# A two-layer adaLN/FFN kernel on one core: the first tile of layer 0 rearranged ahead of the recurrence

## Chip, cores and metric

One NeuronCore of one Trainium2 chip runs the whole kernel as one program. The metric is the device time of one execution in microseconds (us). The engines are named as in the profile: PE is TensorE (PEld its weight loads), DVE is VectorE, ACT is ScalarE, POOL is GpSimd, SP is SyncE, which issues most transfers.

## What is computed

`x` is 4 x 256 x 256 (batch, position, feature). Two layers are added to it, one after the other:

```python
mask = top_k_mask(fside * cond * softmax(x) / sqrt(256), diagonal out, k=2560)      # per batch, 256 x 256 of 0/1
gate = q_act(mask) @ q_w(w_gate).T ; up = q_act(mask) @ q_w(w_up).T                  # MX block quantization, blocks of 32
x = x + q_act(silu(gate) * up) @ q_w(w_down).T                                       # layer 0

# layer 1: a GRU over the 256 positions, its input being the new x, its first state cond
r = sigmoid(i_r + h_r) ; z = sigmoid(i_z + h_z) ; n = tanh(i_n + r * h_n) ; h = (1 - z) * n + z * h
x = x + bit_ffn(h)                                                                   # int8/ternary FFN with RMS norm
```

The 256 steps of the GRU follow one another. Its input part `i = x @ W_ih + b` needs layer 0's result for the same positions.

## The kernel before

The order on every engine is written out by hand, one instruction stream per engine, tied by semaphores. There are four stages.

1. Up to about 133 us: loads, softmax and sort keys, quantization of layer 0's weights, and a search in 2 x 16 passes for the threshold of each batch (`search`, L1050).
2. From there to about 167 us, the stretch that the change touches. DVE takes the final mask: `gt` (above the threshold), `eq` (equal to it), `rank` (a running count of the ties, written over `klo`), `left` (how many ties are still wanted), `tie` (written over `hit`) and `sel`. `ties(j)` and `select(j)` (L1112, L1126) do this for position half j: half 0 feeds tiles 0 to 3, half 1 tiles 4 to 7. PE transposes `sel` into PSUM (`mask_transpose`, L736), and ACT copies it to `selT` (`mask_copy`, L524).
   Tile 0 (32 positions x 4 batches = 128 rows) of layer 0 then runs with nothing of the recurrence beside it: gate and up products in two halves of 512 columns (L752), sigmoid (ACT L562), two multiplications and a block maximum (DVE L1179, L1185, L1189), block exponent and its reciprocal `mr` (L1193 to L1199), scaling to fp8 `y8` (POOL, `ffn0_scale`, L392), clamping `yc` (DVE L1205), scaling back `iq` (POOL, `ffn0_dequant`, L401), eight transposes (L778), copies to `iqT` (ACT L566), the down product (L789), and the sum with x in `x1buf` (DVE L1208). The GRU's input products are twelve 128 x 128 fp32 products (L810, two matmul records each); their results go through ACT (L552) and DVE (L1217) to the gates' banks and to `gin`.
   In the same stretch lie the recurrent weights (`whs`, its f16 part `whi` by ACT L654 and the rest `wlo` by DVE L1336), the sums of |w| of the second FFN (`weight_sum`, ACT L522), their mean (PE L962, DVE L1339), and the constant part `gin` by POOL (`n_bias`, L375).
3. From 167 to about 581 us: eight blocks of 32 GRU steps. A step is 48 small products on PE (L907), two sigmoids and a tanh on ACT (L617, L619, L621), and on DVE the scans `npre` (L1311) and `hpart` (L1316) with four more small instructions. Behind `npre` and behind the last of them is one slot each, a "mid" slot and an end slot, in which DVE does work of the next tile of layer 0 or of layer 1's FFN for the block before. PE and ACT have such work as well. Slot numbers `at` are 2u for the mid slot and 2u + 1 for the end slot of step u.
4. The last block's FFN, to the end.

PSUM has eight banks: `psA` (two), `psB` (two), `pk` (four: r gates, z gates, n gates, a row of state).

Of the kernel before, what the change touches and what calls it, by code (L numbers as in the profile page):

```python
# [17 lines left out]
P = 128  # L18
# [7 lines left out]
def adaln_ffn_d2(  # L26
# [29 lines left out]
    with ExitStack() as ctx:  # L56
# [237 lines left out]
        mask_bank = [pk[0], psB_bank[1]]  # L294
# [43 lines left out]
        def _(pool):  # L338
# [113 lines left out]
            pool_block(-1, True, False)  # L452
# [10 lines left out]
        def _(act):  # L463
# [72 lines left out]
            def act_gi(u, nblk, npar):  # L536

                if u in GI_ACT:
# [13 lines left out]
                    nc.scalar.activation(dst, gi_bank[j % 2][:, P * (j // 2):P * (j // 2 + 1)].rearrange("p (b u) -> p b u", b=B),  # L552
# [93 lines left out]
            for u in range(STEPS):  # L646
                act_ffn0(u, 0)
                if u in (8, 9, 10):
                    weight_sum(u - 8)
                act_gi(u, 0, 0)  # L650
                if u == 6:

                    act.wait_ge(whs_ok, 1)
                    nc.scalar.copy(whi[:, :, :], whs[:, :, :]).then_inc(whi_ok, 1)  # L654
# [17 lines left out]
        def _(pe):  # L672
# [82 lines left out]
            def pe_ffn0(u, tile, ffn1):  # L755
# [156 lines left out]
            def pe_step(t, par, u, nblk):  # L912
# [33 lines left out]
            for u in range(STEPS):  # L946
                pe_ffn0(u, 0, False)
                if u == 1:
                    pe.wait_ge(zpad_ok, 1)
                    accumulate(0)  # L950
                if u == 3:
                    pe.wait_ge(w0t_ok, 12)
                    accumulate(1)
                if u == 17:
                    pe.wait_ge(rank_ok, 2 * B)
                    pe.wait_ge(left_ok, 1)
                    nc.tensor.matmul(pk[2][:, B:2 * B], onesh[:, :], last[0], start=True, stop=False)
                    nc.tensor.matmul(pk[2][:, B:2 * B], lowerh[:, :], last[1], start=False, stop=True).then_inc(pref_ps, 1)
# [423 lines left out]
```

## Time and profile before

| what | value |
|---|---|
| time, median of 3 runs (lowest to highest) | 605.57 us (604.98 to 606.2) |
| the profiled execution: its time | 605.58 us |
| its span in the trace | 603.9 us |
| busy: PE, DVE, ACT, POOL | 462.8, 458.3, 308.4, 94.7 us |
| the stretch from the end of the search to the first state of the GRU | 133.2 to 169.1 us |

The profiled execution took what the median shows, and 1.7 us of it lie outside the span. Times in the trace count from the start of the span. Each engine works through its list in order, so an instruction starts when its engine is free and its semaphores have been reached. In a row of the timeline, the bracket tells how long the engine stood idle before it and who ended that.

### The profile page before, as it was taken

How to read it: one execution, taken by the hardware profiler on the slowest of the kernel's cores; microseconds unless marked ns; L12 is line 12 of the kernel's file. 1: busy time of each engine (PE TensorE's matmuls, PEld its weight loads, DVE VectorE, ACT ScalarE, POOL GpSimd, SP SyncE). 2: the span in 40 equal slices, each digit the busy share in tenths (PEclk: the TensorE clock that was granted, in tenths of full speed). 3: DMA queues.
4: the chain of work that ended last, by engine and by line, in shares of the span. 5: the costliest groups of instructions: out<-in, count | busy, mean ns of one | idle time of the engine just before them, and what ended most of it. 6: DMA issues, size and time to landing. Idle time of an engine off the chain costs nothing.

```text
span 603.9 us, 24300 instructions
## 1 busy us (share of the span) xinstructions
PE 462.8 (77%) x9741; PEld 369.7 (61%) x9741; DVE 458.3 (76%) x2311; ACT 308.4 (51%) x1573; POOL 94.7 (16%) x232
## 2 busy tenths in 40 slices
PE   2000466664587999999999999999999999978762
PEld 2000344443466987886787788688778768866641
DVE  4999999998868768757866875885786687567543
ACT  4149766655445635554554464455456346535423
POOL 3050000000403001500410230050041024002002
PEclk9555556556555555555555555555555555555555
DMA  8404200000000000000000000000000000000000
GB/s 290 163 1 134 76 2 1 2 1 1 1 3 3 3 3 4 3 4 11 4 4 11 4 4 3 12 4 4 12 3 4 11 4 4 3 12 2 4 10 9
DMA packets 8329, 12.58 MB, mean 21 GB/s; under 512 B 764, under 2 KB 6936, under 8 KB 8216
## 3 DMA queue, kind: packets, MB, share of 16 engines
q1 hardware_dynamic: 8072, 10.50, 5.1%
q8 instruction: 76, 1.25, 0.9%
q10 hardware_dynamic: 144, 0.52, 0.4%
q14 instruction: 37, 0.30, 0.2%
HBM read 9.98 MB, written 1.05 MB: 18 GB/s over the span
## 4 chain that ended last, share of the span: by engine, by line
PE 59%; DVE 25%; ACT 10%; issue 4%; DMA 1%; POOL 1%; SPq 1%; ACTq 0%; DVEq 0%; POOLq 0%
PE pk L907 37%; PE psA L810 7%; PE psA L752 7%; DVE hit L1056 6%; DVE hpart L1316 3%; ACT w_d L489 2%; ACT wq L489 2%; DVE sg L1070 2%; PE psB L789 2%; PE psB L867 1%; DVE low L1063 1%; ACT rrow L617 1%; ACT zrow L619 1%; DVE pk L1311 1%; PE psB L778 1%
## 5 line engine op out<-in xcount | busy, mean ns | idle before, releaser
L907 PE MATMUL pk<-hpart,whi 128*128 128x4 f16 (+1 forms) x5120 | 226.9, 167 | 0.0
L907 PE MATMUL pk<-hpart,wlo 128*128 128x4 f16 x3072 | 186.8, 168 | 23.7 <-DVE hpart L1316 18.3
L907 PEld LDWEIGHTS pk<-hpart,wlo 128*128 128x128 f16 x3072 | 142.5, 105 | 91.9 <-DVE hpart L1316 88.9
L907 PEld LDWEIGHTS pk<-hpart,whi 128*128 128x128 f16 x5120 | 195.8, 103 | 0.0
L617 ACT ACTIVATE rrow<-pk 128x8 f32<-128x8 f32 x256 | 46.0, 180 | 138.5 <-PE pk L907 136.8
L1311 DVE TENSOR_TENSOR_SCAN pk<-rrow,pk 128x24 f32<-128x24 f32 x256 | 54.2, 212 | 70.5 <-ACT rrow L617 58.5
L619 ACT ACTIVATE zrow<-pk 128x8 f32<-128x8 f32 x256 | 46.2, 181 | 63.1 <-PE pk L907 63.1
L682 PE MATMUL psA<-onesb,hit 128*128 128x1 bf16 x512 | 33.7, 170 | 58.1 <-DVE hit L1056 54.6
L1316 DVE TENSOR_TENSOR_SCAN hpart<-zrow,pk 128x24 f16<-128x24 f32 x256 | 52.0, 203 | 31.7 <-ACT pk L621 31.1
L810 PE MATMUL psA<-x1buf,wih 128*128 128x128 f32 x192 | 65.0, 450 | 1.1 <-DVE pk L1217 1.0
L682 PEld LDWEIGHTS psA<-onesb,hit 128*128 128x128 bf16 x512 | 23.5, 107 | 64.5 <-issue 51.3
L1321 DVE TENSOR_TENSOR hpart<-pk,hpart 128x8 f16<-128x8 f32 x256 | 44.2, 173 | 8.9
L624 ACT COPY pk<-gin 128x24 f32<-128x24 f32 x256 | 48.8, 191 | 0.5 <-PE pk L893 0.5
L810 PEld LDWEIGHTS psA<-x1buf,wih 128*128 128x128 f32 x192 | 47.7, 312 | 1.6 <-DVE pk L1217 1.2
L1318 DVE TENSOR_TENSOR_SCAN pk<-zrow,pk 128x24 f32<-128x24 f32 x256 | 47.5, 186 | 0.0
L1056 DVE TENSOR_SCALAR hit<-khi,low,sg 128x512 bf16<-128x512 int16 x128 | 46.5, 406 | 0.1
L621 ACT ACTIVATE pk<-pk 128x8 f32<-128x8 f32 x256 | 45.3, 177 | 0.2 <-DVE pk L1311 0.2
L1322 DVE TENSOR_SCALAR pk<-pk 128x8 f32<-128x8 f32 x256 | 42.2, 165 | 0.0
L1323 DVE COPY bigS<-pk 128x8 f32<-128x8 f32 x256 | 39.6, 155 | 0.0
L752 PE MATMUL psA<-wq,hqT 128*128 128x256 bf16 x128 | 34.7, 407 | 0.8 <-ACT hqT L577 0.5
L415 POOL TENSOR_TENSOR c_g<-c_inv,wmean 128x1 f32<-128x1 f32 x8 | 1.5, 190 | 203.1 <-DVE c_inv L1247 203.1
L686 PE MATMUL psB<-cnt_sb,onesh 128*128 128x2 f16 x66 | 12.3, 187 | 18.0 <-ACT cnt_sb L498 18.0
(227 smaller groups left out, 768.4 us busy)
## 6 DMA issues: line engine op xcount, KB each, us to landing
w_g<-in_L_ffn_w_gate_dram SPq DMA_DIRECT2D x2, 1024.0 KB, 6.1
w_u<-in_L_ffn_w_up_dram SPq DMA_DIRECT2D x2, 1024.0 KB, 7.4
w_d<-in_L_ffn_w_down_dram SPq DMA_DIRECT2D x2, 1024.0 KB, 8.0
xs<-in_x_dram SPq DMA_DIRECT2D x4, 256.0 KB, 6.5
out_dram<-res SPq DMA_DIRECT2D x32, 32.0 KB, 1.6
whh<-in_L_cond_W_hh_dram SPq DMA_DIRECT2D x1, 768.0 KB, 9.7
wih<-in_L_cond_W_ih_dram SPq DMA_DIRECT2D x1, 768.0 KB, 10.9
cond_bc<-in_cond_dram ACTq DMA_DIRECT2D x1, 512.0 KB, 5.2
```

What stands on the lines that cost most here:

```text
L617: nc.scalar.activation(rrow[:, :, 2], ps_r[:, gate_cols(par, u)], ACT.Sigmoid, scale=inv_s).then_inc(r_ok, 1)
L619: nc.scalar.activation(zrow[:, :, 2], ps_z[:, gate_cols(par, u)], ACT.Sigmoid, scale=neg_s).then_inc(z_ok, 1)
L621: nc.scalar.activation(hrow[:, u % 2, :, 0], npre[:, :, 2], ACT.Tanh, scale=inv_s).then_inc(tanh_ok, 1)
L624: nc.scalar.copy(ps_n[:, 0:3 * GC], gin[:, par, u].rearrange("p g e -> p (g e)")).then_inc(ncopy_ok, 1)
L682: mm = nc.tensor.matmul(psA_bank[g][:, b % 2:b % 2 + 1], masks_of[masks][:, b, c * P:(c + 1) * P], onesb[:, 0:1], start=(c == 0), stop=(c ...
L752: return nc.tensor.matmul(ps[:, 256 * sub:256 * sub + 256], lhsT, wT[:, c, 512 * half + 256 * sub:512 * half + 256 * sub + 256], start=(c ...
L810: mm = nc.tensor.matmul(gi_bank[j % 2][:, P * (j // 2):P * (j // 2 + 1)], wih[:, c, m * P:(m + 1) * P], x1buf[:, npar, c, :], start=(c == ...
L907: mm = nc.tensor.matmul(o, lhsT, rhs, start=False, stop=(last is not None and k == KC - 1), skip_group_check=True)
L1056: v.tensor_scalar(hit[:, b, :], keys[:, b, :], low[s][:, b:b + 1], sg[s][:, b:b + 1], ALU.subtract, ALU.is_ge).then_inc(hit_ok, 1)
L1311: v.tensor_tensor_scan(flat(npre[:, :, :]), flat(rrow[:, :, :]), ps_n[:, 0:3 * GC], 0.0, ALU.mult, ALU.add).then_inc(npre_ok, 1)
L1316: v.tensor_tensor_scan(flat(part[:, 0, :, :]), flat(zrow[:, :, :]), flat(hold), 0.0, ALU.mult, ALU.add).then_inc(hhi_ok, 1)
L1318: v.tensor_tensor_scan(flat(hnew), flat(zrow[:, :, :]), flat(hold), 0.0, ALU.mult, ALU.add).then_inc(h32_ok, 1)
```

## The change

All of it lies in stage 2 and in the first block of stage 3.

- **POOL's part of tile 0.** `pool_block(-1)` goes; DVE does the two small scalings, the two `y8`, and the two `iq` itself, in line with its own work. POOL's second `n_bias` then follows the first at once.
- **Two more banks.** The second 512 columns of gate and up of tile 0 go to `psB` instead of waiting for `psA`; all 16 products are in one row on PE. The down product goes to `psA`, in two parts, four chunks of both columns first. The six GRU input results go to three banks (`gi_at`).
- **The mask copy.** The two column halves of `selT` lie in two banks, `pk[0]` and `pk[2]`; ACT copies one, DVE the other.
- **Low recurrent weights.** `wlo` moves from behind `select(1)` to just behind `iq`.
- **Weight sums and means.** Two of the three `weight_sum` go ahead of the mask copy on ACT; the mean's product goes among the GRU input products, and so does the one that clears the n gates' bank (`accumulate_n`).
- **Ties of half 1.** `ties(1)` (`eq` and four `ranks`) goes behind `x1buf`; `room`, `tied` and `select` of half 1 go to slots 0 to 4, 8 and 30 of block 0. PE's two products with `rank` go right before the first step, into `psB`.
- PE's wait for all four of ACT's gate results moves from the front of the first step to its z products.

```diff
+        mask_bank = [[pk[0], pk[2]], [psB_bank[1], psB_bank[1]]]
+        def gi_at(nblk, j):
+            if nblk:
+                return gi_bank[j % 2][:, P * (j // 2):P * (j // 2 + 1)]
+            return (psA_bank[1], psA_bank[0], psB_bank[0])[j % 3][:, P * (j // 3):P * (j // 3 + 1)]
+
+        SEL1 = {0: "left", 1: 0, 2: 1, 3: 2, 4: 3, 8: (0, 1), 30: (2, 3)}
...
             n_bias(0)
-            pool_block(-1, True, False)
             n_bias(1)
...
-            for c in range(KC):
-                mask_copy(0, c)
+            weight_sum(0)
+            weight_sum(1)
+            mask_copy(0, 0)
...
+            act_ffn0(14, 0)
+            act_ffn0(15, 0)
+            act_gi(21, 0, 0)
+            act_gi(23, 0, 0)
             act.wait_ge(ginit, 3)
             act.wait_ge(gi_ok, 2)
             act.wait_ge(acc_ok, 3)
             n_share(0, 0)
+            act_gi(28, 0, 0)
+            act_gi(30, 0, 0)
...
+            for q in range(16):
+                up = q // 4 % 2
+                mm = gate_up(q, (psA_bank, psB_bank)[q // 8][up], selT[:, q % 2, 0, :], w0uT if up else w0gT)
...
+            for part in range(2):
+                pe.wait_ge(iqT_ok, part + 1)
+                for hc in range(KC):
+                    for c in range(4 * part, 4 * part + 4):
+                        mm = nc.tensor.matmul(psA_bank[hc][:, 0:P], w0dT[:, c, hc * P:(hc + 1) * P], iqT[:, c, :],
+                                              start=(c == 0), stop=(c == IC - 1))
...
+            dve.wait_ge(selT_ps, 1)
+            v.tensor_copy(mask_sb(0, 1), mask_ps(0, 1)).then_inc(selT_ok, 1)
             dve.wait_ge(gsc_ok, 1)
             v.tensor_scalar(flat(whs[:, :, :]), flat(whh[:, :, :]), gsc[:, 0:1], None, ALU.mult).then_inc(whs_ok, 1)
...
+            for half in range(2):
+                sl, bl = slice(512 * half, 512 * half + 512), slice(16 * half, 16 * half + 16)
+                v.tensor_tensor(blocks(y8[:, sl]), blocks(inter[:, sl]), over_blocks(mrs[:, bl]), ALU.mult,
+                                saturate=False).then_inc(y8_ok, 1)
+            for at in (23, 24):
+                dve_ffn0(at // 2, at % 2 == 0, 0, 0)
...
+            def dve_select(u, mid):
+                what = SEL1.get(2 * u + (not mid))
+                if what == "left":
+                    room(1)
+                elif isinstance(what, int):
+                    tied(1, what)
+                elif what:
+                    for b in what:
+                        select(1, b)
```

DVE from the reciprocal `mr` (the last `RECIPROCAL` of tile 0's exponents) to the GRU. Names: `klo` holds `rank`, `hit` holds `tie`, `y` is `y8`, `whh` is `whs`, `bigA` is the intermediate of tile 0. Before:

```order
L1199 RECIPROCAL mr<-ms 128x32 [waits ms_ok]
L1205 TENSOR_SCALAR yc<-y 128x512 [waits y8_ok,const0] x2
L1115 TENSOR_SCALAR eq<-bigS,thr 128x256 x4
L1119 SCALAR_TENSOR_TENSOR klo<-onesb,eq 128x256 [waits eq_ok] x4
L1208 TENSOR_TENSOR x1buf<-psB,bigE 128x256 [waits x1_ps]
L1131 TENSOR_TENSOR left<-need,pk 128x4 [waits pref_ps,need_ok]
L1135 SCALAR_TENSOR_TENSOR hit<-klo,left,eq 128x256 [waits left_ok,rank_ok]
L1135 SCALAR_TENSOR_TENSOR hit<-klo,left,eq 128x256 x3
L1139 TENSOR_TENSOR sel<-hit,gt 128x256 [waits tie_ok] x4
L1336 TENSOR_TENSOR wlo<-whh,whi 128x1536 [waits whi_ok]
L1217 TENSOR_SCALAR pk<-psA,gs,biasS 128x4x32 [waits acc_ok,gi_ps] x2
```

and after:

```order
L1245 RECIPROCAL mr<-ms 128x32 [waits ms_ok]
L1387 TENSOR_SCALAR ms<-ms 128x32 [waits ms_ok]
L1389 TENSOR_SCALAR mrs<-mr 128x32 [waits mr_ok]
L1393 TENSOR_TENSOR y<-bigA,mrs 128x512 [waits mrs_ok]
L1393 TENSOR_TENSOR y<-bigA,mrs 128x512
L1251 TENSOR_SCALAR yc<-y 128x512 [waits y8_ok,const0] x2
L1401 TENSOR_TENSOR iq<-yc,ms 128x512 [waits yc_ok,ms16_ok]
L1401 TENSOR_TENSOR iq<-yc,ms 128x512 [waits yc_ok]
L1403 TENSOR_TENSOR wlo<-whh,whi 128x1536 [waits whi_ok]
L1405 TENSOR_SCALAR pk<-h0s 128x8 [waits w0t_ok]
L1406 COPY pk<-h0s 128x8
L1408 TENSOR_TENSOR x1buf<-psA,bigE 128x256 [waits x1_ps]
```

The `y` and `iq` have come to DVE, `wlo` stands ahead of `x1buf`, and `eq`, `klo`, `hit` and `sel` of half 1 have gone from ahead of it.

PE between the last input products of the GRU and its first step. Before:

```order
L810 MATMUL psA<-x1buf,wih 128x128 [waits gid_ok]
L810 MATMUL psA<-x1buf,wih 128x128
L962 MATMUL pk<-wsum,meanf 128x3 [waits left_ok,wsum_ok]
L893 MATMUL pk<-onesb,selT 128x24 [waits wmean_ok]
L907 MATMUL pk<-hpart,wlo 128x4 [waits wlo_ok,hhi_ok,gi_ok,gid_ok]
```

and after:

```order
L828 MATMUL psA<-x1buf,wih 128x128 [waits gi_ok]
L828 MATMUL psA<-x1buf,wih 128x128
L828 MATMUL psB<-x1buf,wih 128x128 [waits gid_ok]
L828 MATMUL psB<-x1buf,wih 128x128
L995 MATMUL psB<-klo,onesh 128x4 [waits rank_ok]
L996 MATMUL psB<-klo,lowerh 128x4
L925 MATMUL pk<-hpart,wlo 128x4 [waits hhi_ok,wlo_ok,gid_ok]
```

The mean's product and the clearing one have gone up among the input products; the two products with `rank` stand between them and the first step.

DVE in the first step of block 0, after:

```order
L1368 SCALAR_TENSOR_TENSOR pk<-rrow,pk 128x24 [waits r_ok,n_ps,lnw_in,grow_ok]
L1163 TENSOR_TENSOR left<-need,psB 128x4 [waits pref_ps,need_ok]
L1373 SCALAR_TENSOR_TENSOR hpart<-zrow,pk 128x24 [waits tanh_ok]
L1375 SCALAR_TENSOR_TENSOR pk<-zrow,pk 128x24
L1378 TENSOR_TENSOR hpart<-pk,hpart 128x8 [waits h32_ok]
L1379 TENSOR_SCALAR pk<-pk 128x8
L1380 COPY bigS<-pk 128x8
L1169 SCALAR_TENSOR_TENSOR hit<-klo,left,eq 128x256 [waits left_ok,rank_ok]
```

`left` and the first `hit` of half 1 stand in the mid slot and the end slot, which were empty there.

## Rows read from the trace of the kernel before

**Rows 1.** The page: the chain that ended last, its shares of the span by line.

```profile
PE pk L907 37%; PE psA L810 7%; PE psA L752 7%; DVE hit L1056 6%; DVE hpart L1316 3%; ACT w_d L489 2%; ACT wq L489 2%; DVE sg L1070 2%; PE psB L789 2%; PE psB L867 1%; DVE low L1063 1%; ACT rrow L617 1%; ACT zrow L619 1%; DVE pk L1311 1%; PE psB L778 1%
```

**Rows 2.** Chain that ended last, 130 to 170 us: start us, us, what.

```profile
150.23 1.51 issue
```

**Rows 3.** Timeline of DVE, 130 to 171 us: start, busy, what, [idle before, releaser].

```profile
134.77 1.14 DVE L1115 TENSOR_SCALAR eq<-bigS,thr 128x256 bf16<-128x256 f32 x4
...
144.77 0.75 DVE L1179 TENSOR_TENSOR bigA<-sig,psA 128x256 f32<-128x256 f32 x2
...
147.33 0.75 DVE L1179 TENSOR_TENSOR bigA<-sig,psA 128x256 f32<-128x256 f32 x2 [0.43 <-ACT sig L562]
...
154.84 3.01 DVE L1115 TENSOR_SCALAR eq<-bigS,thr 128x256 bf16<-128x256 f32 x4
...
160.25 0.39 DVE L1208 TENSOR_TENSOR x1buf<-psB,bigE 128x256 f32<-128x256 f32 x1
...
160.97 1.67 DVE L1135 SCALAR_TENSOR_TENSOR hit<-klo,left,eq 128x256 bf16<-128x256 f16 x4
162.56 0.89 DVE L1139 TENSOR_TENSOR sel<-hit,gt 128x256 bf16<-128x256 bf16 x4
163.37 1.75 DVE L1336 TENSOR_TENSOR wlo<-whh,whi 128x1536 f16<-128x1536 f32 x1
...
169.07 0.20 DVE L1316 TENSOR_TENSOR_SCAN hpart<-zrow,pk 128x24 f16<-128x24 f32 x1 [0.23 <-ACT pk L621]
```

**Rows 4.** Timeline of ACT, the same stretch.

```profile
141.88 1.07 ACT L526 COPY selT<-pk 128x512 bf16<-128x512 bf16 x2 [4.65 <-PE pk L739]
```

**Rows 5.** Timeline of POOL, the same stretch.

```profile
155.07 2.10 POOL L401 TENSOR_TENSOR iq<-yc,ms 128x512 bf16<-128x512 bf16 x2 [0.77 <-DVE yc L1205]
...
157.60 1.09 POOL L380 COPY gin<-biasS 128x128 f32<-128x128 f32 x2
```

**Rows 6.** Timeline of PE, the same stretch.

```profile
141.63 1.06 PE L698 MATMUL pk<-identb,wq 128*128 128x128 bf16 x8
143.09 1.01 PE L752 MATMUL psA<-w0gT,selT 128*128 128x256 bf16 x4 [0.40 <-ACT selT L526]
...
158.51 1.46 PE L789 MATMUL psB<-iqT,w0dT 128*128 128x128 bf16 x12 [0.25 <-ACT iqT L566]
...
160.70 3.78 PE L810 MATMUL psA<-x1buf,wih 128*128 128x128 f32 x16
165.50 1.16 PE L810 MATMUL psA<-x1buf,wih 128*128 128x128 f32 x8 [1.02 <-DVE pk L1217]
...
169.34 0.27 PE L907 MATMUL pk<-hpart,wlo 128*128 128x4 f16 x4
```

**Rows 7.** A stretch: length, busy of PE, PEld, DVE, ACT, POOL, then PEclk (granted clock).

```profile
164.00:165.00 1.00, 0.48 (x4) 0.29 (x3) 1.00 (x1) 0.00 (x0) 0.00 (x0) 0.97 0.00 0
```

**Rows 8.** Instructions of single lines: min/median/max ns, first and last start us.

```profile
L1102 DVE TENSOR_TENSOR bigS<-bigA,klo x4: 684/685/686, 97.9 to 99.8; 128x512 f32<-128x512 f32 x4
L1232 DVE TENSOR_SCALAR wq<-psA x5: 411/416/425, 188.3 to 195.7; 128x512 bf16<-128x512 bf16 x5
L522 ACT ACTIVATE cond_bc<-w_g x1: 1912/1912/1912, 148.6 to 148.6; 128x2048 bf16<-128x2048 f32 x1
L1205 DVE TENSOR_SCALAR yc<-y x16: 413/416/1182, 153.4 to 499.0; 128x512 bf16<-128x512 fp8e4 x16
L1119 DVE TENSOR_TENSOR_SCAN klo<-onesb,eq x8: 657/668/764, 135.8 to 159.7; 128x256 f16<-128x256 bf16 x8
```

**Rows 9.** Timeline of DVE in block 0, 170.5 to 174.5 us.

```profile
170.67 0.20 DVE L1316 TENSOR_TENSOR_SCAN hpart<-zrow,pk 128x24 f16<-128x24 f32 x1 [0.28 <-ACT pk L621]
...
173.36 0.21 DVE L1311 TENSOR_TENSOR_SCAN pk<-rrow,pk 128x24 f32<-128x24 f32 x1
173.48 0.41 DVE L1179 TENSOR_TENSOR bigA<-sig,psA 128x256 f32<-128x256 f32 x1
173.86 0.20 DVE L1316 TENSOR_TENSOR_SCAN hpart<-zrow,pk 128x24 f16<-128x24 f32 x1
```

More of the change, by code:

```diff
@@ L644, in act_block @@
                         act_w1(u)
[L646 to L654, printed above, removed]
+            for half in range(2):
+                act.wait_ge(g0_ps, half + 1)
+                nc.scalar.activation((sig0, sig)[half][:, :], (psA_bank, psB_bank)[half][0], ACT.Sigmoid).then_inc(sig0_ok, 1)
+            act.wait_ge(whs_ok, 1)
+            nc.scalar.copy(whi[:, :, :], whs[:, :, :]).then_inc(whi_ok, 1)
+            weight_sum(2)
             act.wait_ge(gsi_ok, 2)
@@ L945, in _ @@
             pe.wait_ge(wih_in, 16)
[L946 to L958, printed above, removed]
-                pe_gi(u, 0, 0)
@@ new lines, in _ @@
+            for u in range(GI_FIRST, GI_FIRST + 12):
+                pe_gi(u, 0, 0)
+                if u == GI_FIRST + 3:
+                    pe.wait_ge(wsum_ok, 3)
+                    nc.tensor.matmul(pk[2][:, 16:19], meanf[:, :], wsum[:, :], start=True, stop=True).then_inc(wtot_ps, 1)
+                if u == GI_FIRST + 7:
+                    pe.wait_ge(wmean_ok, 1)
+                    accumulate_n()
+            pe.wait_ge(rank_ok, 2 * B)
+            nc.tensor.matmul(psB_bank[1][:, 0:B], onesh[:, :], last[0], start=True, stop=False)
@@ L965, in _ @@
+            nc.tensor.matmul(psB_bank[1][:, 0:B], lowerh[:, :], last[1], start=False, stop=True).then_inc(pref_ps, 1)
             pe.wait_ge(gid_ok, 2)
-            pe.wait_ge(gi_ok, 4)
             pe.wait_ge(wlo_ok, 1)
@@ L1178, in dve_ffn0 @@
                     dve.wait_ge(sig0_ok, tile * 2 + (q // 2 + 1))
-                    v.tensor_tensor(inter[:, 256 * q:256 * q + 256], sig0[:, sl], psA_bank[0][:, sl], ALU.mult).then_inc(gs0_ok, 1)
+                    if not tile and q > 1:
+                        v.tensor_tensor(inter[:, 256 * q:256 * q + 256], sig[:, sl], psB_bank[0][:, sl], ALU.mult).then_inc(gs0_ok, 1)
+                    else:
+                        v.tensor_tensor(inter[:, 256 * q:256 * q + 256], sig0[:, sl], psA_bank[0][:, sl], ALU.mult).then_inc(gs0_ok, 1)
                 if at in (7, 9, 14, 15):
@@ L1184, in dve_ffn0 @@
                     dve.wait_ge(u0_ps, tile * 2 + (q // 2 + 1))
-                    v.tensor_tensor(inter[:, sq4], inter[:, sq4], psA_bank[1][:, sl], ALU.mult).then_inc(inter_ok, 1)
+                    up = psB_bank[1] if not tile and q > 1 else psA_bank[1]
+                    v.tensor_tensor(inter[:, sq4], inter[:, sq4], up[:, sl], ALU.mult).then_inc(inter_ok, 1)
                 if at in (10, 11, 16, 17):
@@ L1300, in dve_slot @@
                 elif isinstance(blk, int) and blk == 0:
+                    dve_select(u, mid)
                     dve_w1(u, mid)
@@ L1344, in _ @@
             v.tensor_copy(first[:, :, 2], h0s[:, :]).then_inc(grow_ok, 1)
+            dve.wait_ge(x1_ps, 2)
+            v.tensor_tensor(x1buf[:, 0, :, :], psA[:, :].rearrange("p (c n) -> p c n", c=KC)[:, :, 0:P],
+                            xT[:, :, 0, :], ALU.add).then_inc(x1_ok, 1)
+            ties(1)
+            ranks(1, 0)
+            dve.wait_ge(wtot_ps, 1)
+            v.tensor_scalar(wmean[:, :], pk[2][:, 16:19], 1e-5, None, ALU.max).then_inc(wmean_ok, 1)
+            ranks(1, 1)
+            dve_ffn0(24, True, 0, 0)
+            dve.wait_ge(wmean_ok, 1)
+            v.reciprocal(wsc[:, :], wmean[:, :]).then_inc(wsc_ok, 1)
+            ranks(1, 2)
+            dve_ffn0(26, True, 0, 0)
+            ranks(1, 3)
             dve.wait_ge(grow_ok, 6)
```

111 lines of the change are left out of this document (66 added, 45 removed).

## Prediction

> **What bounds the kernel.** I read the page first. The chain that ended last spends 37% of the span in the recurrence's small products (L907), more than in any other line [rows 1]. The change leaves the steps as they are, but for a few DVE instructions in block 0. So the question is when the recurrence starts, and I use one milestone: the start of the first `hpart` scan, 169.07 us [rows 3]. Whatever moves it moves the end by as much, as long as the steps keep their length.
>
> Next I read the chain in the stretch before it, and then the timelines. Layer 0's tile 0 goes from engine to engine there, with one engine at work at a time. Three things stand out. Between `mr` (ends 150.23, where the wait begins) and `iq` (ends 157.17) DVE and POOL hand over to one another three times, and 1.51 us of this is POOL not starting although `mr` is there [rows 2, 5]. While POOL does `iq`, DVE needs 3.01 us for four `eq` that took 1.14 us at 134.77 [rows 3, 5]. After `x1buf`, DVE does four `hit`, four `sel` and `wlo` (160.97 to 165.12), and PE stands for 1.02 us until DVE has emptied a bank [rows 3, 6].
>
> **The walk through the stretch, part by part.** Each milestone is given before and after. The work up to the transposed mask (141.85) is the same.
>
> Mask copy. ACT needs 1.07 us for two halves, so about 0.54 each [rows 4]. A DVE copy of 512 bf16 columns out of PSUM takes 0.42 [rows 8]. Both halves are there at 142.45, but PE has eight `w_d` transposes queued ahead until 142.69 [rows 6]. The gate products start at 142.7 instead of 143.09. The two weight sums ahead on ACT cost nothing: each is 1.91 and 0.2 for its readout [rows 8], 4.2 together, and ACT stood idle for 4.65 there [rows 4]. The cover left is 0.4 us; if it were gone, ACT's half of the copy would come late by the excess.
>
> Gate, up and two more banks. With the sum of 16 + 4 products in one row, ACT's second sigmoid comes about 0.9 us earlier. That gains the 0.43 for which DVE waited at 147.33 [rows 3]. But DVE pays 0.42 for its mask copy, ahead of `whs` (141.87) and all that follows up to the first multiplication at 144.77. So **the two extra banks and the mask copy cancel**: 144.77 + 0.42 = 145.2, then twice 2.13 (from 144.77 to 0.43 before 147.33) and 0.8 for the exponents (what is left from 147.33 + 2.13 to 150.23) give `mr` at 150.3; before it was 150.23. What becomes late behind the removed wait is DVE itself.
>
> `mr` to `iq`. DVE does two small scalings in turn (0.2 each by their spacing), then two `y8` and two `iq`, 512 elements with two inputs. The nearest row is an fp32 one of 512 elements, 0.685 busy, the four starting every 0.64 [rows 8]. The two `yc` take 0.41 each when POOL is quiet, the 1.18 being the one beside POOL's `y8` [rows 8]. Sum: 0.4 + 4 x 0.64 + 2 x 0.41 = 3.8, less the overlap of neighbours, 3.7, so `iq` is done at 154.0 instead of 157.17: **3.2 us gained**. No row shows DVE writing fp8. The lower bound is the rate of a two-input instruction on 16-bit data, as `sel` has it: four of 256 in 0.89, so 0.4 for 512, which is 1 us less in all. The upper bound is POOL's own 1.05 each [rows 5], 1.6 more. I take 0.64, since one input of each is fp32.
>
> `iq` to `x1buf`. Transposes and the ACT copy are as before, 1.3 from 157.17 to 158.5, when the next product starts. Of the down products, 8 instead of 12 remain behind the second copy, 12 taking 1.46 [rows 6], so about 1.05. `x1buf` no longer stands behind the last `rank` scan: products end at 159.97, it starts at 160.25 [rows 3, 6]. It takes 0.39. Sum with two handovers of 0.05: 2.85, so 156.8 instead of 160.64. `wlo` (1.75) and two small ones fit in DVE's wait, 154.0 to 155.9, and cost nothing; had the down product been faster by 0.4, they would be on the path.
>
> Input products. The 24 records took 3.78 for 16, a wait of 1.02, and 1.16 for 8 [rows 6]. The wait goes, with the third bank and no `hit` and `sel` ahead of the emptying. The mean's product and the clearing one add about 0.3. Sum 5.3: done at 162.1, before 166.66. The eight at 1.16 ran at the upper clock level (2.4 GHz), which was granted from 164 on, 0.97 of that microsecond [rows 7], after PE had worked without a pause from 160.70; 0.145 each against 0.236 for the sixteen. At the lower level, 8 take 1.9, and the sum would be 0.7 more. I take the same pattern as before, since PE's work is as dense.
> The Trainium skill (TensorE: Matmul & The Clock Gate, Part 1) says that the array's clock is throttled by default and released by sustained activity, and that idling brings the throttle back. By this the longer unbroken row of products could bring the rise forward as well as keep it; the trace agrees as to the direction, the 0.97 standing behind 3.3 us of unbroken work.
>
> DVE beside them: `eq` 1.14 [rows 3] and one `rank` (0.6 to 0.67 [rows 8]) to 158.6, the mean once PE's product is there (about 159.0), `rank`, r gate (taken at 0.4 like `x1buf`, its product is ready at 159.8), `rank`, second r gate (ready at 160.8), last `rank` to 162.0. **This is as late as PE** (162.1). PE's two products with `rank` wait for it, and behind them is queued the whole recurrence. If DVE were 1 us slower here, the start would be later by 0.9.
>
> First step. Before, PE waited for the mean, ACT's copy and a bank. Now PE goes on at 162.2; the z products' wait for ACT's last gate result (162.1 + 0.5) is over before PE comes there. From a step's first product to the next `hpart` is 1.33 (169.34 to 170.67) [rows 6, 9]: first `hpart` at **163.6 instead of 169.07, 5.5 us earlier**.
>
> Ties in block 0. Four `hit` take 1.67, four `sel` 0.89 [rows 3], so 2.56 come into the recurrence. I take an end slot to hold one `hit`, for `npre` comes later behind it than `hpart` behind a mid slot. A mid slot holds an instruction of 0.41 with nothing lost: `hpart` starts 0.50 after `npre` with it (173.36 to 173.86) [rows 9]. A `hit` (1.67/4 = 0.42 by spacing, more in busy time) in a mid slot (two), and a pair of `sel` (0.45 by spacing; two), are over by some 0.05 to 0.1 each. I take 0.3. The bounds are 0 (it is pushed aside by PE's own length) and 2.56.
>
> Sum: 5.5 - 0.3 = 5.2 us less. The profiled execution took 605.58, like the median of 605.57, so **600.4 us**.
>
> **A rule weighed.** POOL's second `n_bias` (157.17 to 158.69) ran beside some of the `rank` scans, of which the slowest took 0.76 against a median of 0.67 [rows 5, 8]; now it runs at 145 to 147 beside tile 0's multiplications. By the rows this costs 0.1. The `eq` beside POOL's `iq`, 3.01 against 1.14 [rows 3], show that more is possible.
> The Trainium skill (SBUF — State Buffer, on the shared GPSIMD/Vector port) says that this port pair is an exclusive lock, taken by a GpSimd instruction or by a VectorE one in a 2-port mode or with two SBUF inputs, and that the loser blocks in full. The slow `eq` agrees. The multiplications have one input in PSUM, so by the rule they take no lock and the sum stays; were they blocked in full, 1.5 would be lost.
>
> **Rivals.**
> 1. *POOL's `n_bias` blocks DVE in tile 0*, in full: 600.4 + 1.5 = 601.9. For it: the 3.01 us `eq`. Against it: the scan beside the same `n_bias` lost 0.1. Chance 0.06.
> 2. *The rear is later*: the clock stays at its lower level over all 24 records, or DVE's `rank` chain ends late. 600.4 + 0.7 to 1.0 = 601.3. For it: both engines arrive within 0.1 us of each other, so either is enough. Chance 0.17.
> 3. *The ties show in the steps*: mid slots cannot take more than 0.41 and every excess costs a step's rhythm, and the early slots have nothing else to hide behind: half of 2.56, so 1.3 instead of 0.3, 601.4. For it: in the step with slot work DVE has no idle time in front of either scan [rows 9]. Chance 0.08.
> 4. *It doesn't do what it says*: the hand-overs vanish from POOL, but DVE's own waits between dependent instructions take their place, so that `mr` to `iq` is 5 us instead of 3.7: 601.7. Chance 0.04.
> 5. *Slower*: writing fp8, or the repeated small operand, is slow on DVE. It decides in the two `y8` and two `iq`: beyond 0.64 + 5.2/4 = 1.94 us each the kernel is slower than before; at 2.5 it is 600.4 + 4 x 1.86 = 607.8. For it: no row has such a write. Against it: reading fp8 takes DVE 0.41 for 512, and POOL needs 1.05 [rows 5, 8]. Chance 0.03.
>
> **Numbers.** The forecast as worked out has 0.60. A measurement of this kernel can tell about 0.2% (1.2 us) from no change. Each of rivals 1 to 4 alone remains faster by more than that (below 604.4); several of them in full at once, which would come to no change, get 0.02. So faster 0.95 (0.60 + 0.06 + 0.17 + 0.08 + 0.04), same 0.02, slower 0.03. The range goes from 599.2 (16-bit rate in `iq`, no cost of the ties) to 602.3 (rivals 1 to 4).
>
> **What would show it.** Right: the first `hpart` at 163.2 to 164.2; `y8` and `iq` on DVE at 0.69 busy each; `mr` still ending near 150.3, with no wait for the second sigmoid; no idle time of PE between input products; the block-0 period of `hpart` at 1.59 also with `hit` in a slot, or 1.7 in four steps. Wrong: `mr` later than 151 (rival 1 or a late ACT), PE idle in front of its products with `rank` (rival 2), the time from the first `hpart` to the last changed by over 0.5 us (rival 3).

## The result and the profile after

| | median of the runs (lowest to highest) | the profiled execution's span |
|---|---|---|
| before | 605.28 us (604.56 to 606.2) | 603.9 us |
| after | 599.9 us (599.54 to 600.15) | 597.8 us |

The ratio is 0.991, with a 95% interval from 0.9893 to 0.9927. The forecast was 600.4 us, with a range from 599.2 to 602.3.

To compare executions, I count from the start of the first `gt` instruction, where the search has ended. That start itself moves between 132.4 and 133.5 us from one execution to the next, without pattern in the kernels. Up to the end of `x1buf`, kernels with the same code there repeat to 0.03 us. The end of the input products does not, and a section below shows why.

| us after the first `gt` | first mult. | `mr` ends | `iq` ends | `x1buf` ends | input products end | first `hpart` | from there to the end |
|---|---|---|---|---|---|---|---|
| before | 11.59 | 17.04 | 23.99 | 27.46 | 33.48 | 35.89 | 434.83 |
| after | 11.89 | 16.75 | 20.17 | 23.26 | 28.48 | 30.26 | 435.07 |

So of the 6.1 us between the spans, 5.63 lie in the stretch. The start came 0.71 earlier by chance, and the rest is 0.24 longer. By part, the 5.63 are 0.29 up to `mr`, 3.53 from there to `iq`, 0.38 to `x1buf`, 0.80 in the input products and 0.63 behind them. Timeline of DVE after (start, busy, what, idle time before and its releaser), to be held against [rows 3]:

```profile
141.23 0.42 DVE L1190 COPY selT<-pk 128x512 bf16<-128x512 bf16 x1
...
143.49 0.50 DVE L1209 TENSOR_SCALAR h0s<-cols,gsc 128x8 f32<-128x8 f32 x1
...
144.36 0.74 DVE L1224 TENSOR_TENSOR bigA<-sig,psA 128x256 f32<-128x256 f32 x2
...
146.34 0.74 DVE L1222 TENSOR_TENSOR bigA<-sig,psB 128x256 f32<-128x256 f32 x2
...
148.87 0.35 DVE L1245 RECIPROCAL mr<-ms 128x32 f32<-128x32 f32 x1
...
149.47 1.30 DVE L1393 TENSOR_TENSOR y<-bigA,mrs 128x512 fp8e4<-128x512 f32 x2
150.68 0.76 DVE L1251 TENSOR_SCALAR yc<-y 128x512 bf16<-128x512 fp8e4 x2
151.35 1.29 DVE L1401 TENSOR_TENSOR iq<-yc,ms 128x512 bf16<-128x512 bf16 x2
152.56 1.75 DVE L1403 TENSOR_TENSOR wlo<-whh,whi 128x1536 f16<-128x1536 f32 x1
...
155.31 0.42 DVE L1408 TENSOR_TENSOR x1buf<-psA,bigE 128x256 f32<-128x256 f32 x1 [0.85 <-PE psA L982]
155.65 1.13 DVE L1146 TENSOR_SCALAR eq<-bigS,thr 128x256 bf16<-128x256 f32 x4
...
160.47 0.68 DVE L1151 TENSOR_TENSOR_SCAN klo<-onesb,eq 128x256 f16<-128x256 bf16 x1
162.29 0.21 DVE L1368 TENSOR_TENSOR_SCAN pk<-rrow,pk 128x24 f32<-128x24 f32 x1 [1.14 <-ACT rrow L628]
...
162.73 0.20 DVE L1373 TENSOR_TENSOR_SCAN hpart<-zrow,pk 128x24 f16<-128x24 f32 x1 [0.17 <-ACT pk L632]
```

The walk from `mr` to `iq` lies on one engine now and takes 3.42 us where it took 6.94. The wait for the second sigmoid is gone, `eq` takes 1.13 instead of 3.01, and behind `wlo` DVE still stands idle for 0.85 before `x1buf`. PE's timeline, against [rows 6]:

```profile
152.10 1.21 PE L793 MATMUL psB<-identb,iq 128*128 128x128 bf16 x8 [5.78 <-DVE iq L1401]
153.38 1.89 PE L982 MATMUL psA<-iqT,w0dT 128*128 128x128 bf16 x16
155.78 2.08 PE L828 MATMUL psA<-x1buf,wih 128*128 128x128 f32 x8 [0.52 <-DVE x1buf L1408]
157.65 0.43 PE L990 MATMUL pk<-wsum,meanf 128*128 128x3 f32 x2
157.94 1.20 PE L828 MATMUL psB<-x1buf,wih 128*128 128x128 f32 x4
158.93 1.01 PE L828 MATMUL psA<-x1buf,wih 128*128 128x128 f32 x4
159.78 0.18 PE L911 MATMUL pk<-onesb,selT 128*128 128x24 bf16 x1
159.81 0.69 PE L828 MATMUL psA<-x1buf,wih 128*128 128x128 f32 x4
160.34 0.61 PE L828 MATMUL psB<-x1buf,wih 128*128 128x128 f32 x4
161.21 0.18 PE L995 MATMUL psB<-klo,onesh 128*128 128x4 f16 x1 [0.27 <-DVE klo L1151]
```

Two things are to be seen. All 16 down products run in one row behind the first copy to `iqT`. And there is no idle time between input products, but 0.27 us in front of the product that wants the last `rank`. The records fall from 0.25 us each to 0.15 at the end. The granted clock says why (a stretch of 1 us each: busy of PE, PEld, DVE, ACT, POOL, then PEclk):

```profile
158.00:159.00 1.00, 1.00 (x6) 1.00 (x6) 0.76 (x2) 0.56 (x1) 0.00 (x0) 0.50 0.00 0
...
160.00:161.00 1.00, 0.95 (x8) 0.75 (x7) 1.00 (x3) 0.63 (x3) 0.00 (x0) 1.00 0.00 0
```

0.50 is the lower level (1.2 GHz), 1.00 the upper one (2.4 GHz), as in [rows 7].

### The profile page after: what moved, and what is told of

It is laid out like the page before. It is cut to its first block, busy times and chain, and to the rows that moved or that the text cites. A ratio compares the mean times of both kernels' runs of the same rounds, so it can differ in the third digit from the quotient of the medians.

```text
span 597.8 us, 24301 instructions
## 1 busy us (share of the span) xinstructions
PE 461.3 (77%) x9741; PEld 370.0 (62%) x9741; DVE 458.0 (77%) x2318; ACT 308.9 (52%) x1572; POOL 89.6 (15%) x226
## 4 chain that ended last, share of the span: by engine, by line
PE 60%; DVE 25%; ACT 9%; issue 3%; DMA 1%; SPq 1%; POOL 0%; DVEq 0%; POOLq 0%; ACTq 0%
PE pk L925 37%; PE psA L828 8%; PE psA L767 7%; DVE hit L1087 6%; DVE hpart L1373 3%; ACT w_d L501 2%; ACT wq L501 2%; DVE sg L1101 2%; PE psB L802 2%; PE psB L885 1%; DVE low L1094 1%; ACT rrow L628 1%; PE psB L793 1%; ACT zrow L630 1%; DVE pk L1368 1%
## 5 line engine op out<-in xcount | busy, mean ns | idle before, releaser
L828 PE MATMUL psA<-x1buf,wih 128*128 128x128 f32 x184 | 63.7, 455 | 0.5 <-DVE x1buf L1408 0.5
```

The costliest lines, as they stand in the source:

```text
L828: mm = nc.tensor.matmul(gi_at(nblk, j), wih[:, c, m * P:(m + 1) * P], x1buf[:, npar, c, :], start=(c == 0), stop=(c == KC - 1))
```

## The experiments

All of them are edits of the kernel after. Each compares itself with runs of the kernel before on the same chip, whose medians were 605.55, 606.33 and 606.21 us in the three sets. None leaves out a part of the computation; two add products whose results nobody reads. "First `hpart`" counts from the first `gt`, and 30.26 is the value after.

| | time, us | ratio to before (95%) | `mr` | `iq` | `x1buf` | products end | first `hpart` |
|---|---|---|---|---|---|---|---|
| e_pool | 605.3 | 0.9987 (0.9978 to 0.9996) | 16.75 | 25.75 | 28.58 | 34.77 | 36.09 |
| e_pool2 | 605.57 | 0.9988 (0.998 to 0.9997) | 16.75 | 24.29 | 27.13 | 32.51 | 35.71 |
| e_wake | 608.92 | 1.0049 (1.0036 to 1.0061) | 16.74 | 28.43 | 31.27 | 37.45 | 39.86 |
| e_banks | 599.98 | 0.991 (0.9895 to 0.9925) | 16.84 | 20.25 | 23.35 | 29.23 | 30.54 |
| e_mask | 599.6 | 0.9895 (0.988 to 0.991) | 16.52 | 19.94 | 23.03 | 28.83 | 30.14 |
| e_sums | 600.04 | 0.9895 (0.9879 to 0.9911) | 16.74 | 20.16 | 23.25 | 28.43 | 30.25 |
| e_port | 599.38 | 0.9892 (0.9877 to 0.9907) | 16.42 | 19.84 | 22.93 | 26.30 | 28.67 |
| e_wlo | 601.64 | 0.992 (0.9906 to 0.9934) | 16.74 | 20.17 | 23.25 | 28.25 | 31.86 |
| e_rank | 600.04 | 0.99 (0.9885 to 0.9915) | 16.74 | 20.15 | 23.25 | 28.92 | 30.23 |
| e_ties | 602.28 | 0.9946 (0.9932 to 0.9959) | 16.74 | 20.16 | 23.26 | 28.87 | 32.14 |
| e_warm | 597.98 | 0.9864 (0.985 to 0.9878) | 16.74 | 20.17 | 22.37 | 25.76 | 28.11 |
| e_best2 | 597.74 | 0.9865 (0.9851 to 0.9879) | 16.52 | 19.94 | 22.86 | 26.20 | 27.76 |

### POOL's part goes back to POOL (e_pool, e_pool2, e_wake)

```diff
             n_bias(0)
+            pool_block(-1, True, False)
             n_bias(1)
...
-            v.tensor_scalar(mrs[:, :], mr[:, :], 2.0 ** -4, None, ALU.mult).then_inc(mrs_ok, 1)
...
-                v.tensor_tensor(blocks(iq[:, sl]), blocks(yc[:, sl]), over_blocks(ms16[:, bl]), ALU.mult).then_inc(iq_ok, 1)
```

> The changed kernel with one part undone: POOL does the two small scalings, y8 and iq of tile 0 again, all else as changed. Theory (the hand-over between VectorE and GpSimd was the largest term): from mr to the end of iq takes 6.9 us as before instead of 3.4, so the time is about 603.4 us, 3.5 above the changed kernel's 599.9. Rival (the hand-over was cheap, the gain came from the order of the rest): at most 601.5.

It lost 5.8 us at the first `hpart`: the whole gain and a little more. POOL's timeline in e_pool, and under it DVE's:

```profile
144.54 0.61 POOL L393 COPY gin<-biasS 128x128 f32<-128x128 f32 x2
152.16 0.23 POOL L400 TENSOR_TENSOR mrs<-mr,c_down 128x32 f32<-128x32 f32 x1 [7.00 <-issue]
...
155.48 3.43 POOL L414 TENSOR_TENSOR iq<-yc,ms 128x512 bf16<-128x512 bf16 x2 [0.77 <-DVE yc L1252]
```

```profile
149.56 0.35 DVE L1246 RECIPROCAL mr<-ms 128x32 f32<-128x32 f32 x1
...
155.25 1.74 DVE L1390 TENSOR_TENSOR wlo<-whh,whi 128x1536 f16<-128x1536 f32 x1
```

`iq` took 3.43 instead of the 2.10 of [rows 5], because DVE's `wlo`, with two operands in SBUF, ran beside it to 156.99. The 1.33 in excess is the stretch from `iq`'s start to near `wlo`'s end, 1.51. And `mrs` started 2.25 us behind `mr`, not 1.51 as in [rows 2]. Two further kernels take these apart. In e_pool2 `wlo` moves behind the last `rank`:

> As e_pool (GpSimd does tile 0's scaling), but wlo stands behind the last rank, where it cannot run beside GpSimd's iq. In e_pool iq took 3.43 us instead of 2.10 and overlapped wlo. Theory (a collision of wlo with iq made e_pool dearer than the undone part): iq takes 2.1 us again, mr to the end of iq 7.0 to 7.7 us instead of 9.0; wlo then costs its own 1.6 us at its late place, so the first hpart comes at about the same time as in e_pool. Rival (iq was slow for another reason): iq again 3.4 us.

```profile
144.55 0.62 POOL L393 COPY gin<-biasS 128x128 f32<-128x128 f32 x2
152.07 0.23 POOL L400 TENSOR_TENSOR mrs<-mr,c_down 128x32 f32<-128x32 f32 x1 [6.91 <-issue]
...
155.40 2.05 POOL L414 TENSOR_TENSOR iq<-yc,ms 128x512 bf16<-128x512 bf16 x2 [0.77 <-DVE yc L1252]
```

`iq` is back at 2.05, so the collision with `wlo` is shown. But `wlo` then stood on the path in front of the first step, and the time stayed as in e_pool. The Trainium skill (SBUF — State Buffer, SBUF: two separate sides) calls the port pair of VectorE and GpSimd an exclusive lock that a VectorE instruction with two SBUF inputs takes against GpSimd's reads. By that rule `iq` stands until `wlo` ends, for 1.51 us, and the trace agrees nearly, with 1.33.

In e_wake, built like e_pool2, two tiny memsets tied to DVE's block maxima were to keep POOL awake ahead of `mr`:

```diff
+            pool.wait_ge(ma_ok, 1)
+            nc.gpsimd.memset(junk[:, 0:1], 0.0)
+            pool.wait_ge(ma_ok, 3)
+            nc.gpsimd.memset(junk[:, 1:2], 0.0)
+            pool_block(-1, True, False)
```

> e_pool2, and GpSimd does two memsets of one column while VectorE computes the block maxima, the last about 1.5 us ahead of mr. Theory (GpSimd starts late at mr because it has just fetched or started nothing for 5 us, and an earlier instruction takes that delay): mrs starts 0.15 us behind mr, as in later tiles, instead of 1.5 to 2.3 us behind. The first hpart is 1.5 to 2 us earlier than in e_pool2. Rival (the delay belongs to the scaling's own instructions): the memsets start at once and mrs is as late as before.

```profile
148.90 0.10 POOL L469 MEMSET junk<- 128x1 f32 x1 [1.88 <-DVE ma L1241]
156.29 0.23 POOL L401 TENSOR_TENSOR mrs<-mr,c_down 128x32 f32<-128x32 f32 x1 [7.29 <-issue]
```

The memsets started at once, and `mrs` 6.3 us behind `mr` (ended at 149.98): 4.15 us lost against e_pool2. My idea of waking the engine fell. The brackets show what the right reading was, and POOL's timeline in the kernel before bears it out:

```profile
144.16 0.61 POOL L380 COPY gin<-biasS 128x128 f32<-128x128 f32 x2
151.74 0.23 POOL L387 TENSOR_TENSOR mrs<-mr,c_down 128x32 f32<-128x32 f32 x1 [6.98 <-issue]
```

In four executions, `mrs` starts 6.9 to 7.3 us behind the end of **POOL's own instruction before it**, wherever `mr` lies. The 1.51 us of [rows 2] are what was left of these 7 when `mr` came. In e_pool `mr` was 0.3 earlier and POOL's copies ended 0.4 later, which makes the 2.25; in e_wake the memset ended 3.8 us later than the copies of e_pool2, and `mrs` was 4.2 later. In the next tile of the kernel before, `mrs` starts 0.15 behind `mr`: only the first one pays. It is POOL's first TENSOR_TENSOR behind the PARTITION_ALL_REDUCE of the early stage, which itself shows 5.65 us of "issue" in front of it. That both are code being loaded fits, but no run shows it. The Trainium skill (GPSIMD Engine Reference, 2.1 Instruction dispatch) puts the first call to a freshly loaded kernel at about 6 us with no visible instruction; the gaps here are 5.65 and 6.9 to 7.3. A small TENSOR_TENSOR on POOL some 10 us earlier would put it to the test; it wasn't tried.

### The front: banks, mask copy, weight sums, POOL's `n_bias`

e_banks gives the second half of gate and up back to `psA`, with the waits that this needs:

```diff
+                if q == 8:
+                    pe.wait_ge(gs0_ok, 2)
+                if q == 12:
+                    pe.wait_ge(inter_ok, 2)
-                mm = gate_up(q, (psA_bank, psB_bank)[q // 8][up], selT[:, q % 2, 0, :], w0uT if up else w0gT)
+                mm = gate_up(q, psA_bank[up], selT[:, q % 2, 0, :], w0uT if up else w0gT)
```

> The second 512 columns of gate and up use psA again and wait until VectorE has read the first, as before. Theory (the banks take away VectorE's wait for the second sigmoid): from the first multiplication to mr 5.5 us instead of 4.9, so about 600.4 us, 0.5 to 0.6 more. Rival (VectorE is the bound there with or without them): no difference, 599.9 us.

PE's second gate products in e_banks, and a stretch of 2 us there (busy times, then PEclk):

```profile
145.05 0.61 PE L767 MATMUL psA<-w0gT,selT 128*128 128x256 bf16 x4 [1.33 <-DVE bigA L1228]
...
145.00:147.00 2.00, 1.66 (x12) 1.01 (x12) 1.98 (x6) 1.30 (x2) 0.19 (x1) 1.00 0.00 0
```

`mr` came 0.09 us later. DVE's second pair of multiplications starts 2.08 behind the first instead of 1.98. But this is what the banks are worth at the upper clock level only. PE waits for DVE to read the first bank, and then DVE waits for PE and the sigmoid, so the length of PE's products shows in full. In e_banks the granted clock was 1.00, and the second sigmoid began 0.65 behind these gate products (145.70). In the kernel before, where PE waits for the same, the clock was 0.50 from 143 to 147, the second sigmoid began 1.10 behind them (145.60 to 146.70), and DVE's second pair stood 2.56 behind the first. The kernel after ran at 0.50 there too. So at the lower level the banks are worth some 0.55, an estimate from these rows (1.10 - 0.65 more than the 0.10 of e_banks); no run takes them away at that level. e_mask lets ACT copy both mask halves:

```diff
             mask_copy(0, 0)
+            mask_copy(0, 1)
...
-            v.tensor_copy(mask_sb(0, 1), mask_ps(0, 1)).then_inc(selT_ok, 1)
```

> ScalarE copies both halves of the mask, VectorE none. Prediction's view (the copy costs VectorE 0.42 us on the path): whs comes 0.34 us earlier, the first sigmoid is ready 0.5 us later, and what is left is a gain of about 0.2 us, 599.7 us. Rival (the split brings the products earlier and that counts): 0.4 us slower, 600.3 us.

`mr` came 0.23 earlier. The copy on DVE costs a little more than it brings. The gate products began 1.68 ahead of DVE's first multiplication here, as in the kernel before, and still the second pair followed 1.99 behind the first (granted clock 0.99 from 144 on): the wait for the second sigmoid does not come back when the products start later. e_sums puts the two weight sums back behind `whi`:

```diff
-            weight_sum(0)
-            weight_sum(1)
             mask_copy(0, 0)
...
             nc.scalar.copy(whi[:, :, :], whs[:, :, :]).then_inc(whi_ok, 1)
+            weight_sum(0)
+            weight_sum(1)
```

> All three weight sums stand behind the second sigmoid and whi on ScalarE, none ahead of the mask copy. Theory (the place ahead of the mask copy is free, and behind it they just no longer fit): ScalarE is busy until 152.95 instead of being free at 148.6, the first iqT copy due at 152.74 comes 0.2 us late, about 600.1 us. Rival (they matter nowhere): 599.9 us.

No milestone moved by more than 0.05. ACT has room for them in either place. e_port holds POOL's `n_bias` back until DVE's small instructions are done:

```diff
+            pool.wait_ge(hlo_ok, 1)
             n_bias(0)
             n_bias(1)
```

> GpSimd's two n_bias wait until VectorE has made the first state's two parts (hlo_ok), so GpSimd does nothing beside h0s. Theory (h0s takes 0.50 us instead of 0.2 because it waits for GpSimd's memset): h0s 0.2 us, mr 0.3 us earlier, about 599.6 us. n_bias then lies wholly beside tile 0's multiplications; if it blocks them (rival 1 of the prediction), mr comes 1 to 1.5 us later, 601.0 us.

```profile
144.12 0.22 DVE L1210 TENSOR_SCALAR h0s<-cols,gsc 128x8 f32<-128x8 f32 x1
...
144.68 0.74 DVE L1225 TENSOR_TENSOR bigA<-sig,psA 128x256 f32<-128x256 f32 x2
```

`h0s` took 0.22 us; after, it took 0.50 and ended at 143.99, when POOL's memset (143.52 to 143.96) had ended. So `mr` came 0.33 earlier. The multiplications take 0.74 a pair, with POOL's copies beside them (144.71 to 145.32 after) or not: the block of rival 1 did not appear for these instructions with one operand in PSUM, while the eight-column one in SBUF stands for POOL's memset. The rest of e_port's gain (1.59 in all at the first `hpart`) is another matter, to which the section on the clock comes.

### The rear: `wlo`, `rank`, ties

e_wlo moves `wlo` from behind `iq` to behind the last `rank`, ahead of the first step:

```diff
-            dve.wait_ge(whi_ok, 1)
-            v.tensor_tensor(wlo[:, :, :], whs[:, :, :], whi[:, :, :], ALU.subtract).then_inc(wlo_ok, 1)
...
             ranks(1, 3)
+            dve.wait_ge(whi_ok, 1)
+            v.tensor_tensor(wlo[:, :, :], whs[:, :, :], whi[:, :, :], ALU.subtract).then_inc(wlo_ok, 1)
```

> wlo goes to VectorE's last place ahead of the recurrence, behind the last rank. Theory (the whole recurrence waits for it, and nothing covers it there): 1.65 us later, about 601.55 us. Rival (PE has other work, so less than half shows): at most 600.7 us.

The first `hpart` came 1.60 later. Its new place is worth all of its length. e_rank puts the `rank` scans ahead of the small instructions that they alternate with:

```diff
             ranks(1, 0)
+            ranks(1, 1)
             dve.wait_ge(wtot_ps, 1)
...
-            ranks(1, 1)
+            ranks(1, 2)
...
-            ranks(1, 2)
-            dve_ffn0(26, True, 0, 0)
             ranks(1, 3)
+            dve_ffn0(26, True, 0, 0)
```

> Half 1's rank scans 1 to 3 each stand one place earlier (ahead of the mean, of the first and of the second r gate). Theory (the last rank ends 0.2 us behind the last input product and PE waits 0.27 us for it): the wait goes, the first hpart comes 0.25 us earlier, about 599.65 us. Rival (PE then meets another wait, the gates of ScalarE or VectorE): no difference, 599.9 us.

PE's 0.27 us in front of its `rank` product were gone, and yet the first `hpart` stood at 30.23: the input products ended 0.44 later, at the lower clock level for longer. It doesn't tell what the order is worth by itself. e_ties takes the ties of half 1 out of block 0 and puts them ahead of the first step:

```diff
-        SEL1 = {0: "left", 1: 0, 2: 1, 3: 2, 4: 3, 8: (0, 1), 30: (2, 3)}
+        SEL1 = {}
...
+            room(1)
+            for b in range(B):
+                tied(1, b)
+            for b in range(B):
+                select(1, b)
```

> Half 1's left, four tie and four sel stand ahead of the first step of the recurrence instead of in the slots of block 0. Theory (slots hide nearly all of their 2.56 us): the first hpart comes 2.9 us later, the part from there to the end is 0.3 us shorter, so about 602.5 us. Rival (half of the work shows in the steps): the part from the first hpart to the end is 1.3 us shorter, so about 601.5 us.

```profile
161.79 1.67 DVE L1169 SCALAR_TENSOR_TENSOR hit<-klo,left,eq 128x256 bf16<-128x256 f16 x4
163.38 0.89 DVE L1175 TENSOR_TENSOR sel<-hit,gt 128x256 bf16<-128x256 bf16 x4
164.19 0.20 DVE L1368 TENSOR_TENSOR_SCAN pk<-rrow,pk 128x24 f32<-128x24 f32 x1
```

The first `hpart` came 1.88 later and the time from there to the end was 434.98, as against 435.07, a difference within the scatter of that stretch (434.90 to 435.37 in kernels with the same slots). So the slots in block 0 hold 2.56 us of work for nothing that can be told, and ahead of the first step it costs 1.9, not 2.56: DVE worked from 161.53 on and had stood idle until 162.29 in the kernel after, while PE and ACT made the first gates. (The input products ended 0.39 later in this execution, but PE's products with `rank` started at 161.22, after at 161.21, so this is no part of the 1.9.)

### The clock, and the fastest version

From the end of `x1buf` to the end of the input products, the same 24 records took 5.22 us after, 3.37 in e_port, 5.67 in e_rank, 5.80 in e_mask, 5.88 in e_banks and 6.19 in e_pool. PE's program from the `iq` transposes to there is the same in all of these. The granted clock in e_port, and in e_rank (stretches of 1 us, as above):

```profile
155.00:156.00 1.00, 0.58 (x6) 0.31 (x3) 0.38 (x2) 0.00 (x0) 0.00 (x0) 0.66 0.00 0
...
157.00:158.00 1.00, 1.00 (x12) 1.00 (x11) 1.00 (x4) 0.95 (x2) 0.00 (x0) 1.00 0.07 16
```

```profile
160.00:161.00 1.00, 1.00 (x6) 0.94 (x6) 0.98 (x3) 0.01 (x1) 0.00 (x0) 0.50 0.00 0
```

In one the upper level came before the input products began, in the other it had not come five microseconds later. It is not set by the kernel's text alone: e_wlo (5.00) and e_rank have the same instructions as the kernel after up to `x1buf` and reached it at the same moment, within 0.02. Up to 2.8 us hang on it between the profiled executions. Whether e_port's edit has a part in its 3.37 isn't shown; its profiled execution, 598.53, was the fastest of its four, the others taking 599.36 to 599.87. To hold the clock up, e_warm puts 44 products without use into PE's idle time between tile 0's gate products and the transposes, four behind each event on DVE:

```diff
+            for s, n in ((gs0_ok, 3), (inter_ok, 3), (inter_ok, 4), (ma_ok, 3), (ma_ok, 4), (me_ok, 1), (mr_ok, 1),
+                         (y8_ok, 1), (y8_ok, 2), (yc_ok, 1), (yc_ok, 2)):
+                pe.wait_ge(s, n)
+                for _ in range(4):
+                    nc.tensor.matmul(pk[2][:, 256:512], identb[:, :], onesb[:, :], start=True, stop=True)
```

> The changed kernel with 44 filler products on PE (256 columns, into an unused half of pk2) in groups of four behind VectorE's steps between the gate products and the transposes, where PE was idle; they change no result. Theory (PE's clock falls in that gap, and the down and input products then run at the lower level): the granted clock stays near 1.0, x1buf 0.7 us earlier, input products 3.4 us instead of 5.2; VectorE's rank chain then sets the start; first hpart 2.1 us earlier, about 597.8 us. Rival (the fillers are in the way or the clock falls anyhow): no difference or up to 1 us slower.

```profile
147.85 5.50 PE L980 MATMUL pk<-onesb,identb 128*128 128x256 bf16 x44 [1.63 <-DVE bigA L1227]
...
154.25 1.19 PE L987 MATMUL psA<-iqT,w0dT 128*128 128x128 bf16 x16
155.95 1.16 PE L828 MATMUL psA<-x1buf,wih 128*128 128x128 f32 x8 [0.52 <-DVE x1buf L1413]
...
160.12 0.18 PE L1000 MATMUL psB<-klo,onesh 128*128 128x4 f16 x1 [0.84 <-DVE klo L1156]
```

The granted clock was 1.00 from 153 to 161. The down products took 1.19 instead of 1.89, the input products 3.39 instead of 5.22, and the first `hpart` came 2.15 earlier. PE now waits 0.84 for the last `rank`, so DVE has become the bound. The Trainium skill (TensorE: Matmul & The Clock Gate, Part 1) ties the clock to sustained activity, and the trace agrees with it here.

e_best2 adds to e_warm the edits of e_port, e_mask and e_rank, and does three of the four `eq` ahead of `x1buf`:

```diff
+            ties(1, range(3))
             dve.wait_ge(x1_ps, 2)
...
-            ties(1)
+            ties(1, range(3, B))
```

> e_mask, e_port, e_rank and e_warm together, and three of the four eq of half 1 ahead of x1buf. If the terms add (0.3 us for mr by the port, 0.2 by the copy, 0.7 in the down product, 3.4 us input products, and 0.9 less in the rank chain) the first hpart comes 3.1 us earlier than in the changed kernel, about 596.8 us. Rival (the clock does not stay up): 599.3 us.

```profile
154.25 0.87 DVE L1153 TENSOR_SCALAR eq<-bigS,thr 128x256 bf16<-128x256 f32 x3
155.03 0.42 DVE L1414 TENSOR_TENSOR x1buf<-psA,bigE 128x256 f32<-128x256 f32 x1
```

The first `hpart` came 2.50 us earlier than after (3.1 were expected), 0.35 earlier than e_warm, but the times of the two can't be told apart (0.9865 and 0.9864). The `eq` ahead of `x1buf` held it up: the down products had ended at about 154.3. Both versions beat both kernels, by some 0.5% against after (0.9864 against 0.991, both to runs of the kernel before; the intervals don't overlap).

## Why the prediction was right, and which terms were off

Right in size were the whole, the start of the recurrence (forecast 5.5 us earlier, measured 5.63) and these steps: `mr` to `iq` at 3.42 (forecast 3.7), on DVE alone, with the fp8 write at 0.65 an instruction, which ends rivals 4 and 5; the input products at 5.2 (5.3), without idle time between them; `wlo` at no cost, and at 1.6 when its cover goes; the weight sums at nothing. The last `rank` ended at 161.15 and the products at 160.95, 0.2 apart where the forecast had 0.1; of rival 2, the late `rank` took 0.27 us.

That the whole fits so well is in part luck, for the misses cancel: `mr` was 0.36 earlier than in the sum and the walk to `iq` 0.28 shorter, while `x1buf` took 0.24 more and the way from the products to the first `hpart` 0.3 more. What is shown by undoing it is the move from POOL to DVE, the place of `wlo`, and the ties. No run undoes the third bank of the input products, the order of the down product, or the place of `x1buf` ahead of the `rank` scans; their shares are read from the rows.

These terms of the sum were off:

- **"The two extra banks and the mask copy cancel."** `mr` was to be 0.07 later and was 0.29 earlier. DVE's copy delayed the first multiplication by 0.30, not 0.42. From there to `mr` it took 4.86, where the sum had 5.06 (twice 2.13 and 0.8) and the kernel before 5.45. So the removed wait was worth 0.59, and the sum had counted the 0.43 of the bracket: DVE's two pairs start 1.98 apart instead of 2.56. e_banks, at the other clock level, can't be held against the banks' part in this; the rows of before and after, both at the lower level there, fit the 0.5 to 0.6 of its expectation.
- **`iq` to `x1buf`**, forecast 2.85, measured 3.09. I had let eight down products remain behind the second copy. But the two copies follow one another at once (1.19 for both), and at the lower clock PE cannot work through eight products (0.95) in the 0.6 between them; all 16 are on the path from the first copy on, 1.89.
- **The ties in block 0**, forecast 0.3. The time from the first `hpart` to the end grew by 0.24, which is less than it varies between kernels with the same slots (434.90 to 435.37), and by e_ties the slots cost 0.1, which is less again. The chain of waits after does show a `hit` in front of a scan, once in each of two steps:

```profile
163.93 0.46 DVE hit L1169
...
165.49 0.46 DVE hit L1169
```

  But the steps are no longer for it. In e_wlo, with the granted clock at 0.50 from 164 on, the first two steps, with their `hit`, last 1.60 and 1.59 from one `hpart` to the next (164.76, 166.36, 167.95); in the kernel before, at the same level and with empty slots, they last 1.60 and 1.59 too (169.07, 170.67, 172.26). After, the clock was 1.00 until 166, and both steps last 1.57, like the next one, which has multiplications of the next tile in its slots (1.56). So at the lower level the `hit` cost nothing, and rival 3's mechanism is not seen. Whether a step without slot work would be shorter than 1.57 at the upper level, no run shows.
- **The clock.** "I take the same pattern as before" came true in this execution, but the reason given, PE's dense work, does not decide it by itself. The same products took from 3.4 to 6.2 us. The sum agreed with the median partly for that.
- **POOL's late start**, read as 1.51 us behind `mr`, was a fixed 7 us behind POOL's previous instruction. It made no difference to the forecast, since the change takes it off the path, but undoing the change took 5.58 more from `mr` to `iq` where the sum had 3.2: the difference of before and after is 3.52, this wait was 0.74 longer, and the collision with `wlo` is 1.33.

## What to carry to other kernels

When an engine stands with "issue" in front of an instruction although its inputs are there, look at how long it is since that engine's own last instruction, and whether only the first of its kind pays. A chain that hops between DVE and POOL may be worth putting on one of them (3.5 us here), and while POOL works on such a chain, an instruction with two SBUF operands on DVE is best kept away from it (1.33 us here). Where PE idles ahead of a serial stretch of products, products without use are worth a run: here 5.5 us of them brought 2 us.

## What the runs showed of the hardware that was not expected

- POOL's first TENSOR_TENSOR behind its memsets and copies starts 6.9 to 7.3 us behind their end, in four executions; the next tile's starts 0.15 behind its input. The cause is open.
- A DVE instruction on eight fp32 columns in SBUF took 0.50 us beside a POOL memset and 0.22 without it.
- The rise of TensorE's granted clock came before, within or behind the same 24 product records, in executions whose work on PE was the same there: 3.4 to 6.2 us for them.
